# A graph-attention layer: a GpSimd copy in front of VectorE's 32x32 transposes, and eight row tiles each for TensorE and VectorE

**Trace summary.** How to read it: one execution, slowest core, us unless ns; L and a number is a source line. 1 busy time by engine, 2 the same in 40 slices (tenths; PEclk the granted TensorE clock), 3 DMA queues, 4 the chain that set the end, 5 groups by cost and what they waited for, 6 DMA issues and landing times.

```text
span 658.1 us, 8913 instructions
## 1 busy us (share of the span) xinstructions
PE 631.8 (96%) x2581; PEld 382.4 (58%) x2581; DVE 604.5 (92%) x1520; ACT 530.0 (81%) x422; POOL 301.2 (46%) x334
## 2 busy tenths in 40 slices
PE   4399999999999999999999999999999999999998
PEld 3355555665566555665556655666556665556554
DVE  4699999999999999899999999999999999988982
ACT  4588989679996799878997699967899679987871
POOL 0067634655265551755436653465426555120340
PEclk9589999999999999999999999999999999999999
DMA  8999979998698995998969886999859999871101
GB/s 270 295 304 293 288 267 310 284 295 282 175 314 233 297 289 179 265 281 211 309 236 288 252 261 180 283 269 267 283 147 289 268 307 302 260 230 41 64 1 64
DMA packets 166273, 160.13 MB, mean 243 GB/s; under 512 B 17232, under 2 KB 115664, under 8 KB 165328
## 3 DMA queue, kind: packets, MB, share of 16 engines
q1 hardware_dynamic: 166224, 159.56, 82.2%
HBM read 151.06 MB, written 8.45 MB: 242 GB/s over the span
## 4 chain that ended last, share of the span: by engine, by line
PE 88%; DVE 8%; SPq 3%; issue 1%; DMA 0%; DVEq 0%
PE yT_ps L422 63%; PE at_ps L413 21%; DVE block L338 4%; PE side_ps L428 3%; SPq L178 2%; DVE sq_t L347 2%; DVE out_sb L365 1%; DVE f_new L359 1%; PE at_ps L428 0%; DMA adj_sq<-in_adj_dram 0%; DVE part_max L338 0%; DVE z_inv L352 0%; SPq L172 0%; SPq L185 0%; SPq L204 0%
## 5 line engine op out<-in xcount | busy, mean ns | idle before, releaser
L422 PE MATMUL yT_ps<-block,xn 128*128 128x512 f32 x1024 | 503.7, 595 | 0.0
L313 ACT ACTIVATE block<-block,neg_max 128x2048 f32<-128x2048 f32 x128 | 256.6, 2005 | 105.3 <-DVE neg_max L389 105.1
L413 PEld LDWEIGHTS at_ps<-ident,adj_pe 128*128 128x128 f32 x1280 | 211.1, 202 | 178.9 <-issue 154.5
L286 ACT ACTIVATE block<-f_all,f_new 128x2048 f32<-128x2048 f32 x128 | 254.8, 1991 | 1.0 <-DVE f_new L372 1.0
L264 POOL TENSOR_TENSOR xn<-x_in,z_inv 128x128 f32<-128x128 f32 x128 | 106.0, 828 | 306.3 <-DVE z_inv L352 299.0
L338 DVE CUSTOM_DVE_ANT_0 block<-at_ps,block 128x512 f32<-128x512 f32 (+1 forms) x384 | 213.7, 599 | 21.9 <-PE at_ps L413 20.7
L413 PE MATMUL at_ps<-ident,adj_pe 128*128 128x128 f32 x1280 | 214.6, 284 | 12.7 <-DVE part_max L338 10.5
L347 DVE STREAM_TRANSPOSE sq_t<-adj_sq 128x768 f32<-128x768 f32 x128 | 210.3, 1643 | 6.5 <-DMA adj_sq<-in_adj_dram 6.5
L422 PEld LDWEIGHTS yT_ps<-block,xn 128*128 128x128 f32 x1024 | 169.8, 195 | 66.1 <-issue 63.6
L338 DVE CUSTOM_DVE_ANT_0 block<-sq_t,block 128x768 f32<-128x768 f32 x128 | 145.5, 1137 | 0.0
L242 POOL TENSOR_TENSOR products<-x_in,wa_rows 128x512 f32<-128x512 f32 x56 | 72.5, 1294 | 5.9 <-DMA x_in<-in_x_dram 5.9
(11 more groups left out here) (23 smaller groups left out, 44.3 us busy)
## 6 DMA issues: line engine op xcount, KB each, us to landing
adj_pe<-in_adj_dram SPq DMA_DIRECT2D x32, 2560.0 KB, 11.4
adj_sq<-in_adj_dram SPq DMA_DIRECT2D x768, 64.0 KB, 5.1
x_in<-in_x_dram SPq DMA_DIRECT2D x8, 1024.0 KB, 5.5
f_all<-f_dram SPq DMA_DIRECT2D x7, 1024.0 KB, 4.9
out_dram<-out_sb SPq DMA_DIRECT2D x7, 1024.0 KB, 5.6
bias_sb<-in_L_gnn_bias_dram SPq DMA_DIRECT2D x1, 1024.0 KB, 5.6
out_dram<-out_sb SPq DMA_DIRECT2D x4, 256.0 KB, 2.1
f_dram<-f_new SPq DMA_DIRECT2D x7, 8.0 KB, 5.4
```

What stands on the lines that cost most here:

```text
L286: act.activation(block[:, k % BLOCK_BUFS, :], f1_all[:, b % 2, :], ACT.Prelu, bias=f_new[:, b % 2, 1, n:n + 1], scale=1.0, alpha=SLOPE).th ...
L313: act.activation(E, E, ACT.Exp, bias=neg_max[:, k % 4:k % 4 + 1], scale=1.0, accum_out=z_sum[:, k % 4:k % 4 + 1]).then_inc(exp_done, 1)
L413: last = pe.transpose(at_ps[:, c, r * P:(r + 1) * P], tile[:, m], ident[:])
L422: pe.matmul(yT_ps[:, c, :], xn[:, k % (LAG + 1), :], block[:, k % BLOCK_BUFS, cols(c)], start=(n == 0), stop=(n == BLOCKS - 1)).then_inc(m ...
```

**Old kernel.**

| | before |
|---|---|
| time, median of 3 (lowest to highest) | 660.3 us (659.76 to 662.48) |
| the profiled execution: time, span | 659.89 us, 658.1 us |
| TensorE busy (matmul) | 631.8 us, 96% |
| TensorE weight loads | 382.4 us, 58% |
| VectorE busy | 604.5 us, 92% |
| ScalarE busy | 530.0 us, 81% |
| GpSimd busy | 301.2 us, 46% |
| GpSimd: scaling x, mean | 828 ns |
| GpSimd: three operations of a dot product, means | 1294, 998, 471 ns |
| DMA queue 1, share of 16 engines | 82.2%, 159.56 MB |
| granted TensorE clock, mean | 0.984 |

**Task.**

```python
h = einsum('bnf,fo->bno', x, W)
e = h @ a1 + swapaxes(h @ a2, 1, 2)
e = where(e >= 0, e, 0.2 * e)
attention = softmax(adj * e, axis=1)
out = einsum('bij,bjo->bio', attention, h) + bias[None] + x
```

**Change tried.** TensorE transposes eight row tiles in place of ten, in two parts of 512 columns over three PSUM banks used in turn. The remaining 1024 rows are loaded as squares, in 32 loads of 64 KB a unit in place of 24, into two buffers. GpSimd copies the every-fourth columns of a block from them into `sq_in`, up to two blocks ahead, right after it has scaled x; VectorE's transpose reads `sq_in`, which is contiguous. TensorE's order becomes one part of transposes, two of matmuls, twice a block. SyncE issues squares two units ahead and TensorE's rows three units ahead, squares first; at the start it is unit 0, its squares, x of batch 1, the squares of unit 1, unit 1, bias, unit 2.

```diff
@@ -16,9 +16,12 @@
 NEG_BIG = -3.4028234663852886e38
 
 UNIT_BUFS = 3
+SQ_BUFS = 2
+GATHER_BUFS = 2
+SQ_LOAD = 4
 BLOCK_BUFS = 5
 LAG = 2
-SQ_LOAD = 4
+AT_BANKS = 3
 
 
 def gat_kernel(
@@ -45,14 +49,14 @@
     TOTAL = B * BLOCKS
     ALL_UNITS = B * UNITS
 
-    PE_TILES = 10
-    PE_ROWS = PE_TILES * P
+    PE_CHUNKS = CHUNKS // 2
+    PE_ROWS = PE_CHUNKS * CHUNK
+    PE_TILES = PE_ROWS // P
     PER_CHUNK = CHUNK // P
-    PE_CHUNKS = -(-PE_TILES // PER_CHUNK)
     SQ_ROWS = N - PE_ROWS
     SQUARES = SQ_ROWS // SQ
+    PARTS = PE_CHUNKS + 1
     SQ_LOADS = QUADS * SQUARES // SQ_LOAD
-    PARTS = PE_CHUNKS + 1
 
 
     O_STEPS = [3, 4, 5, 6]
@@ -81,7 +85,8 @@
             return ctx.enter_context(nc.semaphore(name))
 
         adj_pe = sb("adj_pe", [P, UNIT_BUFS, PE_TILES, CHUNK])
-        adj_sq = sb("adj_sq", [P, UNIT_BUFS, SQUARES, P])
+        adj_sq = sb("adj_sq", [P, SQ_BUFS, SQUARES, P])
+        sq_in = sb("sq_in", [P, GATHER_BUFS, SQ_ROWS])
         sq_t = sb("sq_t", [P, SQ_ROWS])
         block = sb("block", [P, BLOCK_BUFS, N])
         f1_all = sb("f1_all", [P, 2, N])
@@ -104,14 +109,14 @@
         a12 = sb("a12", [P, 2])
 
         yT_ps = psum("yT_ps", [P, CHUNKS, CHUNK])
-        at_ps = psum("at_ps", [P, PE_CHUNKS, CHUNK])
+        at_ps = psum("at_ps", [P, AT_BANKS, CHUNK])
         side_ps = psum("side_ps", [P, CHUNK])
 
         weights_landed = sem("weights_landed")
         bias_landed = sem("bias_landed")
         x_landed = [sem(f"x_landed{i}") for i in range(2)]
         pe_landed = [sem(f"pe_landed{i}") for i in range(UNIT_BUFS)]
-        sq_landed = [sem(f"sq_landed{i}") for i in range(UNIT_BUFS)]
+        sq_landed = [sem(f"sq_landed{i}") for i in range(SQ_BUFS)]
         zeroed = sem("zeroed")
         ident_ready = sem("ident_ready")
         wT_made = sem("wT_made")
@@ -123,6 +128,7 @@
         first_made = sem("first_made")
         first_drained = sem("first_drained")
         at_made = sem("at_made")
+        sq_gathered = sem("sq_gathered")
         sq_made = sem("sq_made")
         leaky_done = sem("leaky_done")
         s_done = sem("s_done")
@@ -144,7 +150,7 @@
 
         code = ctx.enter_context(nc.Block())
 
-        LAST_BANKS = [at_ps[:, i, :] for i in range(PE_CHUNKS)] + [side_ps[:]]
+        LAST_BANKS = [at_ps[:, i, :] for i in range(AT_BANKS)] + [side_ps[:]]
         assert len(LAST_BANKS) == CHUNKS
 
         def wait(eng, s, value):
@@ -167,10 +173,12 @@
         def _(sp):
             def load_unit(u):
                 b, s, slot = u // UNITS, u % UNITS, u % UNIT_BUFS
-                consumed = PER_UNIT * (u - UNIT_BUFS + 1)
-                wait(sp, at_made, PE_CHUNKS * consumed)
+                wait(sp, at_made, PE_CHUNKS * PER_UNIT * (u - UNIT_BUFS + 1))
                 sp.dma_start(adj_pe[:, slot], adj_by_tile[b, s, :, 0:PE_TILES]).then_inc(pe_landed[slot], 16)
-                wait(sp, sq_made, consumed)
+
+            def load_squares(u):
+                b, s, slot = u // UNITS, u % UNITS, u % SQ_BUFS
+                wait(sp, sq_gathered, PER_UNIT * (u - SQ_BUFS + 1))
 
                 for c in range(0, SQUARES, SQ_LOAD):
                     for q in (0, 2, 1, 3):
@@ -203,20 +211,25 @@
             sp.dma_start(a12[:, 0:1], a1).then_inc(weights_landed, 16)
             sp.dma_start(a12[:, 1:2], a2).then_inc(weights_landed, 16)
             load_x(0)
+            load_unit(0)
+            load_squares(0)
+            load_x(1)
+            load_squares(1)
+            load_unit(1)
+            sp.dma_start(by_unit(bias_sb[:]), bias_rows).then_inc(bias_landed, 16)
+            load_unit(2)
             for u in range(ALL_UNITS):
                 b, s = u // UNITS, u % UNITS
-                if s == 2 and b >= 1 and b + 1 < B:
+                if s == 0 and 0 < b < B - 1:
                     load_x(b + 1)
-                if s == 1 and b >= 1:
-                    spread_f1(b)
-                load_unit(u)
-                if u == 1:
-                    load_x(1)
-                if u == 2:
-                    sp.dma_start(by_unit(bias_sb[:]), bias_rows).then_inc(bias_landed, 16)
-                if s == 0 and b >= 2:
-                    store_out(b - 2)
-            store_out(B - 2)
+                if s == 2 and b + 1 < B:
+                    spread_f1(b + 1)
+                if s == 2 and b > 0:
+                    store_out(b - 1)
+                if u + SQ_BUFS < ALL_UNITS:
+                    load_squares(u + SQ_BUFS)
+                if u + UNIT_BUFS < ALL_UNITS:
+                    load_unit(u + UNIT_BUFS)
             for c in range(CHUNKS):
                 sp.wait_ge(o_drained, CHUNKS * (B - 1) + c + 1)
                 sp.dma_start(out_rows[B - 1, :, c], out_sb[:, rows_of(c)].rearrange("p m f -> p (m f)")
@@ -257,6 +270,16 @@
                 pool.tensor_tensor(out_sb[:, rows_of(part), :], x_in[:, b % 2, rows_of(part), :],
                                    bias_sb[:, rows_of(part), :], ALU.add).then_inc(x_added, 1)
 
+            def gather_squares(k):
+                u, m = k // PER_UNIT, k % PER_UNIT
+                slot = u % SQ_BUFS
+                if m == 0:
+                    pool.wait_ge(sq_landed[slot], 16 * SQ_LOADS * (u // SQ_BUFS + 1))
+                wait(pool, sq_made, k - GATHER_BUFS + 1)
+                square = adj_sq[:, slot].rearrange("p c (a m) -> p m c a", m=PER_UNIT)
+                pool.tensor_copy(sq_in[:, k % GATHER_BUFS].rearrange("p (c a) -> p c a", a=SQ), square[:, m]
+                                 ).then_inc(sq_gathered, 1)
+
             def normalise(k):
                 b, n = k // BLOCKS, k % BLOCKS
                 pool.wait_ge(inv_done, k + 1)
@@ -265,10 +288,14 @@
                                    z_inv[:, k % 4:k % 4 + 1].broadcast_to([P, F]), ALU.mult).then_inc(xn_done, 1)
 
             pool.wait_ge(x_landed[0], 16)
+            gather_squares(0)
+            gather_squares(1)
             for k in range(TOTAL):
                 b, n = k // BLOCKS, k % BLOCKS
                 if k > 0:
                     normalise(k - 1)
+                if k + GATHER_BUFS < TOTAL:
+                    gather_squares(k + GATHER_BUFS)
                 if n in DOT_STEPS and b + 1 < B:
                     dot(b + 1, DOT_STEPS.index(n))
                 if n in ADD_STEPS:
@@ -329,8 +356,7 @@
 
                 if part < PE_CHUNKS:
                     dve.wait_ge(at_made, PE_CHUNKS * k + part + 1)
-                    where = slice(part * CHUNK, min((part + 1) * CHUNK, PE_ROWS))
-                    at = at_ps[:, part, 0:where.stop - where.start]
+                    at, where = at_ps[:, (PE_CHUNKS * k + part) % AT_BANKS, :], cols(part)
                 else:
                     dve.wait_ge(sq_made, k + 1)
                     at, where = sq_t[:], slice(PE_ROWS, N)
@@ -339,12 +365,9 @@
                                          part_max[:, k % 4, part:part + 1]).then_inc(s_done, 1)
 
             def transpose_squares(k):
-                u, m = k // PER_UNIT, k % PER_UNIT
-                slot = u % UNIT_BUFS
-                if m == 0:
-                    dve.wait_ge(sq_landed[slot], 16 * SQ_LOADS * (u // UNIT_BUFS + 1))
-                square = adj_sq[:, slot].rearrange("p c (a m) -> p m c a", m=PER_UNIT)
-                dve.transpose(sq_t[:].rearrange("p (c a) -> p c a", a=SQ), square[:, m]).then_inc(sq_made, 1)
+                dve.wait_ge(sq_gathered, k + 1)
+                dve.transpose(sq_t[:].rearrange("p (c a) -> p c a", a=SQ),
+                              sq_in[:, k % GATHER_BUFS].rearrange("p (c a) -> p c a", a=SQ)).then_inc(sq_made, 1)
 
             def invert(k):
                 dve.wait_ge(exp_done, k + 1)
@@ -403,14 +426,15 @@
         def _(pe):
             def transpose_chunk(k, c):
                 u, m = k // PER_UNIT, k % PER_UNIT
-                slot = u % UNIT_BUFS
+                slot, at = u % UNIT_BUFS, PE_CHUNKS * k + c
                 if m == 0 and c == 0:
                     pe.wait_ge(pe_landed[slot], 16 * (u // UNIT_BUFS + 1))
 
-                wait(pe, s_done, PARTS * (k - 1) + c + 1)
-                for r in range(min(PER_CHUNK, PE_TILES - c * PER_CHUNK)):
+                before = at - AT_BANKS
+                wait(pe, s_done, PARTS * (before // PE_CHUNKS) + before % PE_CHUNKS + 1 if before >= 0 else 0)
+                for r in range(PER_CHUNK):
                     tile = adj_pe[:, slot, c * PER_CHUNK + r, :].rearrange("p (i m) -> p m i", m=PER_UNIT)
-                    last = pe.transpose(at_ps[:, c, r * P:(r + 1) * P], tile[:, m], ident[:])
+                    last = pe.transpose(at_ps[:, at % AT_BANKS, r * P:(r + 1) * P], tile[:, m], ident[:])
                 last.then_inc(at_made, 1)
 
             def multiply_chunk(k, c):
@@ -453,16 +477,21 @@
                 last.then_inc(first_made, 1)
 
             pe.wait_ge(wa_ready, 2)
-            for c in range(PE_CHUNKS):
-                transpose_chunk(0, c)
+            transpose_chunk(0, 0)
```

(16 more changed lines are left out.)

**Estimate beforehand.** It took TensorE, the chain that ended last, and VectorE, busy 92%, as nearly full. 660 less 28 for TensorE's transposes, plus 7 for loads and 6 for GpSimd, gave 645 us, 80% range 618 to 688.

**After the run.** New time over old: 1.166, so slower.

The changed kernel takes 770.66 us (median of four runs, 765.15 to 773.96) against 660.03 us: ratio 1.166, 95% interval 1.160 to 1.171. It is 17% slower, far outside the predicted range of 618 to 688 us.

A forecast was written before the change was run, and what follows sets the result against it.

The forecast's parts named there:

- TensorE's two tiles: TensorE: two of ten transposes a block removed, 256 fewer at 0.108 us each, worth 28 us.
- a contiguous transpose: VectorE: transpose of 1024 columns at 1.22 ns a column, 1.25 us, 0.39 less than the strided one of 768.
- the gather's own length: GpSimd: the strided copy of 1024 columns a block, put at 1.5 to 2.5 us.
- 6 us for what the gather does to GpSimd and VectorE: In 56 blocks with dot products the gather queues ahead of them and collides with VectorE's square multiply: 6 us given back.
- worst case: Gather of 2.5 us or more: a dot block needs 6.1 us of GpSimd, VectorE locked out meanwhile; 685 us, slower 0.37.
- way to the other side: Gather of 2.5 us or more: GpSimd a microsecond over today's in 56 dot blocks, less other blocks' gain; 685 us, slower 0.37.
- 7 us for the loads: SyncE nearly full with 32 square loads a unit, two square buffers, unit 1's TensorE rows behind its squares: 7 us given back.
- 19.6 us for four blocks: Four blocks at the new pace, set against SyncE's about 18.1 us for 32 square loads plus other transfers.

**Why the prediction was wrong.**

The kernel went from 660 to 771 us where 645 was forecast. The main cause is the gather, the strided copy on GpSimd: with it cut to a thirty-second and all else unchanged the kernel took 704.7 us, 66 us less; with the transfers relieved it is worth 77 us (719.5 against 642.9 us). The second cause is the transfers, 51 us with the gather in place (770.7 against 719.5 us). The forecast's sum was 660 − 28 + 7 + 6; the measured one is 660 − 17 + 51 + 77.

**Right: what the change removes.** The forecast said that TensorE's two tiles are worth 28 us and that a contiguous transpose runs at 1.2 ns a column, so that VectorE would not stand in the way. The transpose took 1.235 us for 1024 columns (1.25 forecast), the multiply 1.203 us when undisturbed (1.25 forecast), and with gather and transfers relieved the kernel took 642.9 us with TensorE as 70% of the chain: 17 us under the kernel before, where the forecast had 28. The gain exists, smaller than forecast; it was buried. The Trainium skill, "Advanced Engine Details and Errata", section "SBUF Cachelines", says that two accesses in each 16-byte line are needed for full pace; elements 16 bytes apart cost 2.14 ns a column here and neighbours 1.21, which agrees.

**Right: the gather's own length.** Forecast 1.5 to 2.5 us, measured 2.115 us.

**Wrong, the main step: 6 us for what the gather does to GpSimd and VectorE.** It cost 66 to 77 us. The forecast saw both mechanisms, the gather ahead of the dot products in GpSimd's queue and its collision with VectorE's multiply (the lockout: while one of the two runs, the other waits), and priced them together at a tenth of a microsecond a dot block (6 us over 56). In the eight blocks of a batch with dot products GpSimd had the sum of 0.88 (scaling x) + 2.12 (gather) + 1.68 + 0.88 + 0.46 (dot product) = 6.0 us a block, against the 4.9 us that the forecast wanted a block to take. The forecast's own figures had this: with a gather of 2.0 us, the middle of its range, a dot block needs 0.8 + 2.0 + 2.8 = 5.6 us of GpSimd, 0.7 us too many, which over 56 blocks is an estimate of 39 us before any lockout. It counted this excess only in its worst case. Two things followed. First, GpSimd works its queue off in order, and others wait for its tail: VectorE, which sums the dot products in blocks 6 and 10 of a batch, waited 46.6 us for the last of them, where before it waited for none, and TensorE, ScalarE and the next multiplies stood behind VectorE; blocks 6 and 10 went from 5.88 and 4.80 to 10.56 and 8.36 us. A fill of the same length that reads nothing from SBUF, put in the gather's place, cost 38 us by this alone (743.0 against 704.7 us). Second, the gather starts where VectorE's two-input multiply starts. In blocks with nothing else it happens to miss it: GpSimd's scaling of x waits for the multiply (1.30 us in place of 0.40), and the gather comes behind it. Where a residual addition or a sum delays the multiply, the gather is first, and the multiply waits for it and for the GpSimd operations that follow it. Behind a gather and a products multiply it took 4.42 us in place of 1.2; behind two gathers, two bias additions and a scaling it took 7.12 us. The gather in place of the fill cost 28 us more (770.7 against 743.0 us). The forecast's way to the other side counted a microsecond of GpSimd's excess in each of 56 blocks, less the gain, and came to 685 us. Those 56 us are more than the 38 us that the queue cost by itself and less than the 66 to 77 us of the whole gather; the sum had no price for the lockout, which it named, and none for the transfers.

**Wrong: 7 us for the loads.** The transfers cost 51 to 62 us. The issue time itself was not undersized. The forecast scaled one unit's 13.61 us for 24 loads to 18.1 us for 32; the 24 took 12.9 to 17.9 us over the kernel before (median 15.0), and the 32 took 15.0 to 24.1 us in the kernel after (median 16.2). The error was to compare issue time with 19.6 us for four blocks and stop. The same queue also stands 7.7 us a batch on the landing of f1 (the sums for the next batch, sent through DRAM). Four units at 16.2 us, 3.5 us for the other transfers and these 7.7 us make some 76 us of a batch that should take 78, an estimate that leaves no room for anything else. But the queue also waits until GpSimd has emptied one of only two buffers, and carries x and the output in order: x landed 14 us after its issue in one batch (median 11.4 us, 5.5 before), and GpSimd stood 41.8 us in all for it. Asking for x earlier took 27 us off (743.8 us), though x still took 10.4 us to land. With half as many loads of double size, early x and the output stored ahead of f1, the kernel took 51 us less for the same bytes.

**Left out: the clock.** Behind a wait TensorE had a lower granted clock. In the kernel after it waited 3.4 us for the scaled x before 419.3 us, and the next four matmuls took 3.78 us in place of 1.88; the stretch's granted clock (column PEclk, last but two) is 0.50, that is 1.2 GHz, against 1.00, 2.4 GHz, in an undisturbed stretch:

```profile
392.00:402.40 10.40, 10.40 (x40) 5.99 (x39) 10.26 (x25) 10.40 (x8) 9.58 (x6) 1.00 0.50 134
...
419.30:423.00 3.70, 3.67 (x5) 1.50 (x6) 1.74 (x2) 0.00 (x0) 3.62 (x3) 0.50 0.61 141
```

The mean clock is 0.947 in the kernel after and 1.000 with gather and transfers relieved, where the same matmuls kept TensorE busy for 605.4 us against 647.5 us. With only one of the two causes removed it was 0.965 (gather cut) and 0.964 (transfers relieved). So the clock rose as the waits went; how much of the loss it made up by itself was not separated.

**What stays open.** Queue and lockout were split by one run each, the changed kernel's own runs lie 8.8 us apart, and the fill with the short copy behind it holds GpSimd about 2.4 us, a little longer than the gather, so 38 and 28 us are approximate; how the 51 to 62 us for the transfers divide among load size, early x and the order of output and f1 was measured only for x. With both out of the way TensorE's busy time fell by 26 us (631.8 to 605.4 us), close to the forecast's 28, but it stood idle 9 us more (35.7 against 26.3 us of the span); what holds it there was not tested.

**What to carry to other kernels.**

Moving work to an engine with a low average load has to be priced in the stretch where that engine already works, together with everyone who waits for the tail of its queue: 2.1 us of copy a block on an engine busy 46% cost 66 us. Here a GpSimd copy that read SBUF and started next to a two-input VectorE operation on SBUF held it up, and the longest of those operations against the shortest (7.1 against 1.2 us) showed it better than the mean. When one queue issues all loads, count the issues and the waits inside it for a whole batch; larger and earlier transfers through the same two square buffers took 51 us off, so buffers are not the only thing to try.

**What the runs showed of the hardware.**

- The lockout is not bounded by one GpSimd operation: multiplies of 1.2 us took 4.42 us (a gather and the products multiply behind it) and 7.12 us (two gathers, two bias additions and a scaling). A fill of 2.10 us on GpSimd, which writes SBUF and reads nothing from it, left the same multiply at 1.207 us median.
- A GpSimd copy with elements 16 bytes apart took 1.97 to 2.35 us for 1024 columns, 2.1 ns a column in the median. The Trainium skill, "GPSIMD Engine Reference", section "Performance pitfalls for Q7 kernels", gives about 2.9 cycles an element for kernels written for GpSimd's own cores that read SBUF in steps over 8 bytes; an estimate from it at the page's 1.2 GHz is 2.5 us, and this built-in copy was faster.
- A square load took SyncE as little as 0.47 us with 64 KB (32 in 15.04 us) and 0.48 us with 128 KB (16 in 7.71 us, gather whole and transfers relieved); the medians there are 16.2 us for 32 and 7.9 us for 16. Early in the execution 16 of 128 KB took up to 17.5 us.
